# Another order of the same instructions in an attention step on three engines

### What does this kernel compute?

```python
scores = einsum('bhtd,bhsd->bhts', Q, K) / scale            # retention
ret = einsum('bhts,bhsd->bhtd', scores * Dmask, V)
x = layernorm(x + (norm(ret) * gamma + beta) * swish(x @ Wg + bg) @ Wo + bo)
attn = softmax(einsum('bhqd,bhkd->bhqk', q, k) / sqrt(Hd))  # cross attention to ctx
x = layernorm(x + (attn @ v) @ o_w.T + o_b)
# router: softmax over 4 languages, 8 experts, top 2; then the experts
top_p, top_i = top_k(softmax(x @ router_w.T + router_b + 0.1 * expert_weights), 2)
x = layernorm(x + sum_k(top_p_k * expert(top_i_k, x)))
```

### What was edited?

Instructions change places within the lists of three engines; each list holds the same instructions as before. On TensorE, `score_trans(b4, 0)` goes ahead of `back(T0, oT_x)`, the ranks go behind the value and gate projections, and `score_trans(b4, 1)` goes behind the tail transposes. On ScalarE, the row write goes behind the four query copies and the copy of `oT_ret`, `ret_ln` and `ret_rstd` go ahead of `gate_e`, and `exps(1)` goes behind the copy of the tail. On VectorE, the softmax and the routing operations are reordered, and the reciprocal and the product that make `tail[:, 1]` go behind the additions to `values_pad` and `gl`.

```diff
--- before.py
+++ after.py
@@ -581,32 +581,29 @@
                         last = nc.tensor.transpose(MB[:, S:2 * S], rows_b6[:, r, 0, 0:D], ident_sb[:])
                     last.then_inc(norm_trans, 1)
 
+                if on(b4):
+                    score_trans(b4, 0)
                 if on(b5):
                     wait(pe, oT_x_ready, b5 + 1)
                     back(T0, oT_x, x_back)
-                if on(b4):
-                    score_trans(b4, 0)
 
                 if on(b0) or on(b3) or on(b6):
                     wait(pe, x1T_ready, upto(b3))
                     wait(pe, x2T_ready, upto(b6))
                     if not (on(b3) or on(b6)):
                         wait(pe, qk_ready, 5 * upto(b1))
-                    if batch(i - 2) is not None and batch(i - 2) < NB - 1:
-                        rank(batch(i - 2))
                     if on(b0):
                         wait(pe, ld_xT[b0 % 2], 16 * (b0 // 2 + 1))
                         mm(MB[:, V:V + D], xT[b0 % 2][:], W["Wv"], start=True, stop=True)
                         last = mm(MB[:, GL:GL + D], xT[b0 % 2][:], W["Wg"], start=True, stop=True)
+                    if batch(i - 2) is not None and batch(i - 2) < NB - 1:
+                        rank(batch(i - 2))
                     if on(b3):
                         wait(pe, ld_ctxT[b3 % 2], 16 * (b3 // 2 + 1))
                         last = mm(MB[:, VX:VX + D], ctxT[b3 % 2][:], W["v_w"], start=True, stop=True)
                     if on(b6):
                         last = mm(MB[:, LG:LG + NR], x2T[:], wr_sb[:], start=True, stop=True)
                     last.then_inc(proj_v, 1)
-
-                if on(b4):
-                    score_trans(b4, 1)
 
                 if on(b3):
                     wait(pe, ret_n_ready, upto(b2))
@@ -629,6 +626,7 @@
                         last = nc.tensor.transpose(MB[:, S:2 * S], tail[:, 1, :], ident_sb[:])
                     last.then_inc(tail_trans, 1)
                 if on(b4):
+                    score_trans(b4, 1)
                     score_trans(b4, 2)
                 if on(b2) or on(b5):
                     wait(pe, tailT_ready, tails(i))
@@ -750,10 +748,6 @@
                     wait(act, xs_trans, 4 * b4 + u + 1)
                     act.activation(p_exp[:, u, :], ST[u][:], ACT.Exp, scale=SCALE).then_inc(x_exp, 1)
 
-                def query_groups(groups):
-                    for g in groups:
-                        act.activation(qg[:, g, :], MB[:, 0:S], ACT.Copy, scale=mask_cols[:, g:g + 1]).then_inc(qk_ready, 1)
-
                 def key_groups(groups):
                     for g in groups:
                         act.activation(kxg[:, g, :], MA[:, S:2 * S], ACT.Identity, scale=mask_cols[:, g:g + 1],
@@ -767,23 +761,21 @@
                     wait(act, x1o_ready, b3)
                     act.activation(x1n[:], res[:, 0, :], ACT.Identity, scale=res_rstd[:, 0:1],
                                    bias=res_shift[:, 0:1]).then_inc(x1_ready, 1)
+                if on(b1):
+                    wait(act, proj_qk, b1 + 1)
+                    wait(act, ret_scores, 4 * b1)
+                    act.activation(kT[:], MB[:, S:2 * S], ACT.Copy).then_inc(qk_ready, 1)
+                    for g in range(G):
+                        act.activation(qg[:, g, :], MB[:, 0:S], ACT.Copy, scale=mask_cols[:, g:g + 1]).then_inc(qk_ready, 1)
+                if on(b2):
+                    wait(act, ret_pv, b2 + 1)
+                    act.activation(oT_ret[:], MA[:], ACT.Copy).then_inc(oT_ret_ready, 1)
                 if on(b6):
                     rows_b6, r = row_slot(b6)
                     n = b6 // R4
                     wait(act, row_sent[n % 3], sent(n - 3))
                     act.activation(rows_b6[:, r, :, 0:D], res[:, 1:2, :].to_broadcast([S, 2, D]), ACT.Identity,
                                    scale=res_rstd[:, 1:2], bias=res_shift[:, 1:2]).then_inc(row_ready, 1)
-
-                if on(b1):
-                    wait(act, proj_qk, b1 + 1)
-                    wait(act, ret_scores, 4 * b1)
-                    act.activation(kT[:], MB[:, S:2 * S], ACT.Copy).then_inc(qk_ready, 1)
-                    query_groups(range(2))
-                if on(b2):
-                    wait(act, ret_pv, b2 + 1)
-                    act.activation(oT_ret[:], MA[:], ACT.Copy).then_inc(oT_ret_ready, 1)
-                if on(b1):
-                    query_groups(range(2, G))
                 if on(b5):
                     wait(act, x_pv, b5 + 1)
                     act.activation(oT_x[:], T0[:], ACT.Copy).then_inc(oT_x_ready, 1)
@@ -793,31 +785,28 @@
                         act.activation(x1T[:], MB[:, 0:S], ACT.Copy).then_inc(x1T_ready, 1)
                     if on(b6):
                         act.activation(x2T[:], MB[:, S:2 * S], ACT.Copy).then_inc(x2T_ready, 1)
-                if on(b1):
-                    wait(act, gl_ready, gl_steps(b1))
-                    act.activation(gate_e[:], gl[:, (b1 - 6) % 8, 0:D], ACT.Exp, scale=-1.0).then_inc(gate_e_ready, 1)
                 if on(b2):
                     wait(act, ret_mv_ready, b2 + 1)
                     act.activation(ret_ln[:], ret_mv[:, 1:2], ACT.Ln, bias=eps_ret).then_inc(ret_ln_ready, 1)
-                if on(b4):
-                    exps(0)
                 if on(b2):
                     wait(act, ret_ln_ready, b2 + 1)
                     wait(act, ret_n_ready, b2)
                     act.activation(ret_rstd[:], ret_ln[:], ACT.Exp, scale=-0.5).then_inc(ret_rstd_ready, 1)
                 if on(b1):
+                    wait(act, gl_ready, gl_steps(b1))
+                    act.activation(gate_e[:], gl[:, (b1 - 6) % 8, 0:D], ACT.Exp, scale=-1.0).then_inc(gate_e_ready, 1)
+                if on(b4):
+                    exps(0)
+                if on(b1):
                     wait(act, gate_e_ready, b1 + 1)
                     act.activation(gate_l[:], gate_e[:], ACT.Ln, bias=one).then_inc(gate_l_ready, 1)
-                if on(b1):
                     wait(act, gate_l_ready, b1 + 1)
                     wait(act, gate_s_ready, b1 - 1)
                     act.activation(gate_r[b1 % 2][:], gate_l[:], ACT.Exp, scale=-1.0).then_inc(gate_r_ready, 1)
-                if on(b4):
-                    exps(1)
+                if batch(i - 2) is not None and batch(i - 2) < NB - 1:
+                    gate_pair(batch(i - 2))
                 if batch(i - 1) is not None and batch(i - 1) < NB - 1:
                     gate_exp(batch(i - 1))
-                if batch(i - 2) is not None and batch(i - 2) < NB - 1:
-                    gate_pair(batch(i - 2))
                 if on(b3):
                     wait(act, proj_x, b3 + 1)
                     act.activation(qxT[:], MA[:, 0:S], ACT.Identity,
@@ -828,12 +817,13 @@
                     act.activation(tailT[:, two, :].rearrange("p k s -> p (k s)"), MB[:, two.start * S:two.stop * S],
                                    ACT.Copy).then_inc(tailT_ready, 1)
                 if on(b4):
-                    exps(2)
+                    exps(1)
                 if on(b1):
                     wait(act, ret_scores, 4 * (b1 + 1))
                     wait(act, ret_last_ready, b1)
                     act.activation(ret_raw[:], SC[J - 1][:], ACT.Copy).then_inc(ret_raw_ready, 1)
                 if on(b4):
+                    exps(2)
                     exps(3)
                 if on(b2) or on(b5):
                     wait(act, res_mv_ready, upto(b2) + upto(b5))
@@ -1034,32 +1024,22 @@
                                            res_rstd[:, before].unsqueeze(2), ALU.mult, ALU.mult).then_inc(shift_ready, 1)
                 if on(b4):
                     softmax_max(1)
-                if n2 is not None:
-                    one_hot(n2)
-                if n2 is not None:
-                    one_hot_sum(n2)
-                if on(b4):
                     softmax_sub(0)
+                    softmax_max(2)
+                    softmax_max(3)
                     softmax_sub(1)
-                    softmax_max(2)
                 if on(b2):
                     wait(dve, ret_back, b2 + 1)
                     v.bn_stats(ret_stats[:], heads(MA[:], 0, DH)).then_inc(ret_stats_ready, 1)
-                if on(b4):
-                    softmax_max(3)
+                if n2 is not None:
+                    one_hot(n2)
                 if on(b2):
                     wait(dve, ret_stats_ready, b2 + 1)
                     v.bn_aggr(ret_mv[:], ret_stats[:]).then_inc(ret_mv_ready, 1)
-                if on(b5):
-                    wait(dve, x_back, b5 + 1)
-                    v.reciprocal(den_r[:].unsqueeze(2), heads(T0[:], DH, DH + 1)).then_inc(den_ready, 1)
                 if on(b4):
                     softmax_sub(2)
-                if on(b5):
-                    wait(dve, den_ready, b5 + 1)
-                    wait(dve, tail_trans, tails(i - 1))
```

(45 more changed lines are left out.)

### Where does the old version spend its time?

How to read it: one execution, slowest core, us unless ns; L and a number is a source line. 1 busy time by engine, 2 the same in 40 slices (tenths; PEclk the granted TensorE clock), 3 DMA queues, 4 the chain that set the end, 5 groups by cost and what they waited for, 6 DMA issues and landing times. The chain is left out here.

```text
span 611.2 us, 18069 instructions
## 1 busy us (share of the span) xinstructions
PE 497.6 (81%) x5343; PEld 396.8 (65%) x5344; DVE 452.0 (74%) x1475; ACT 428.5 (70%) x1288; POOL 329.7 (54%) x508
## 2 busy tenths in 40 slices
PE   3779999889889989989988988566789999999600
PEld 2456766666666656666656665444689999999500
DVE  2478888988998998998898898873535666665266
ACT  2478888888888788888878886664726666656426
POOL 1444344345545645554555555323757777787760
PEclk9699999999999999999999999995879999999955
DMA  6470000000100100010001000002222222222082
GB/s 222 148 289 20 10 11 19 11 11 19 38 19 18 32 25 18 19 32 24 20 19 37 19 18 17 17 24 53 81 61 65 68 70 68 66 59 77 26 309 103
DMA packets 30953, 34.58 MB, mean 57 GB/s; under 512 B 5608, under 2 KB 24300, under 8 KB 30496
## 3 DMA queue, kind: packets, MB, share of 16 engines
q1 hardware_dynamic: 26496, 25.07, 13.5%
q0 software_dynamic: 4384, 8.60, 4.2%
HBM read 22.49 MB, written 11.61 MB: 56 GB/s over the span
## 5 line engine op out<-in xcount | busy, mean ns | idle before, releaser
L875 ACT ACTIVATE hT<-bank,w_cur 128x128 f32<-128x128 f32 x284 | 80.8, 373 | 60.7 <-PE bank L668 60.6
L751 ACT ACTIVATE y_all<-bank 128x512 f32<-128x512 f32 x128 | 77.4, 605 | 22.2 <-PE bank L529 19.5
L1011 DVE TENSOR_REDUCE mx<-bank 128x4 f32<-128x512 f32 x128 | 86.5, 679 | 4.0 <-PE bank L519 3.9
L1404 POOL DMA_INDIRECT y_by_token<-y_sb,y_ids x71 | 76.6, 1079 | 19.8 <-issue 15.7
L668 PE MATMUL bank<-xtT,w_cur 128*128 128x128 f32 x568 | 80.4, 288 | 4.8 <-DVE xtT L1222 4.3
L1017 DVE TENSOR_TENSOR y_all<-bank,mx 128x512 f32<-128x512 f32 x128 | 82.8, 668 | 0.0
L529 PE MATMUL bank<-ident_sb,y_all 128*128 128x128 f32 x512 | 77.9, 275 | 4.4 <-ACT y_all L751 3.6
L677 PE MATMUL bank<-w_sb,hT 128*128 x568 | 77.1, 281 | 0.7 <-ACT hT L875 0.7
L1007 DVE TENSOR_TENSOR y_all<-bank,y_all 128x512 f32<-128x512 f32 x96 | 62.4, 685 | 20.4 <-PE bank L519 20.4
L668 PEld LDWEIGHTS bank<-xtT,w_cur 128*128 128x128 f32 x568 | 73.9, 203 | 5.3 <-DVE xtT L1222 4.5
L1366 POOL TENSOR_TENSOR ret_m<-ret_n,gate_mul 128x128 f32<-128x128 f32 x32 | 14.6, 456 | 113.7 <-DVE ret_n L1066 113.7
(11 more groups left out here) (155 smaller groups left out, 1073.6 us busy)
## 6 DMA issues: line engine op xcount, KB each, us to landing
xt<-rows_by_expert SPq DMA_DIRECT2D x71, 65.0 KB
y_all<-y_by_token SPq DMA_DIRECT2D x16, 256.0 KB, 5.6
w1b_sb<-in_w1b SPq DMA_DIRECT2D x1, 2576.0 KB, 10.2
xT<-in_x_T SPq DMA_DIRECT2D x32, 64.0 KB, 2.4
ctxT<-in_ctx_T SPq DMA_DIRECT2D x32, 64.0 KB, 2.9
w_sb<-in_w SPq DMA_DIRECT2D x1, 2048.0 KB, 8.1
out<-y_all SPq DMA_DIRECT2D x8, 256.0 KB, 2.0
x_all<-in_x SPq DMA_DIRECT2D x1, 1536.0 KB, 6.5
```

The lines of the kernel that those rows point to most:

```text
L751: act.activation(p_exp[:, u, :], ST[u][:], ACT.Exp, scale=SCALE).then_inc(x_exp, 1)
L875: act.activation(hT[r % HSLOT][:, c, :], UP[r % USLOT][:, c * TILE:(c + 1) * TILE], ACT.Gelu, bias=w1_cur[r][:, F + c:F + c + 1]).then_inc ...
L1011: v.tensor_reduce(mx[:, G * j:G * j + G], SC[j][:].rearrange("p (g s) -> p g s", g=G), AX.X, ALU.max).then_inc(x_max, 1)
L1404: g.indirect_dma_start(y_rows, bass.IndirectOffsetOnAxis(ap=y_ids[r][:, 0:1], axis=0), y_sb[r][:], None, bounds_check=NOWHERE - 1, oob_is_ ...
```

### How long did it take before?

| what | value |
|---|---|
| time, median of 3 runs | 615.83 us (615.41 to 617.68) |
| profiled execution: its time / its span | 613.02 us / 611.2 us |
| TensorE matmul, weight load: busy | 497.6 us, 396.8 us |
| VectorE, ScalarE, GpSimd: busy | 452.0, 428.5, 329.7 us |
| a step that has `n1`: value matmuls start at | 199.99 us, the next ones at 211.80 us |
| a step that has `n2` | 211.80 us to 224.75 us |
| a plain step behind it | 224.75 us to 236.61 us |

### What happened to the run time?

The edit saved 4.5% of the run time.

The kernel after takes 587.25 us (median of four executions, 586.63 to 593.63) against 616.44 us for the kernel before on the same chips. The ratio is 0.9554 (95% interval 0.9494 to 0.9613): 29 us faster.

The account below looks back on a forecast made before the run. It took TensorE and VectorE, each nearly 89% busy, as the bound, so only waits could go; 1.0 us per four steps, 8 us of 615.83 us over eight groups, gave 608 us, range 599 to 617 us.

Parts of the forecast that it names:

- VectorE's wait for the scores: Attention steps: the decay products' wait for the retention scores, 17.8 us or 0.6 us a step, would be filled by moved work.
- TensorE's wait for `oT_x`: Attention steps: this wait, 8.7 us over 30 steps or 0.3 us a step, would go, a score transpose standing ahead.
- Its bound from idle time: Attention steps: neither order can gain more than TensorE's and VectorE's idle time, about 1.3 us of some 12 us.
- the step that failed first: VectorE: with reciprocal and tail product (0.26, 0.28 us) moved, `ret_n`, the last softmax subtraction and retention scores come about 0.6 us earlier.
- a late tail product: TensorE would wait for it before the tail transpose: 0.2 us in plain steps, some 0.8 us where destinations are formed.
- score transpose 1, moved behind the tail: Moving a score transpose behind the tail adds its ScalarE exponential to the chain before the cross scores; no separate size given.
- a step with destinations no gain: Routing steps that form destinations would fall by nothing, against 0.3 to 0.4 us for a plain step.
- The sum: Whole attention part: 1.0 us gained per four steps, over eight such groups 8 us of 615.83 us.
- TensorE's wait for the copy of `oT_ret`: Attention steps: this wait, 22.8 us, would stay, as the work ahead of that copy is about as long as before.

### Why was the prediction wrong: a gain that needed two chains at once?

The main cause of the measured 29 us is that TensorE's list and the lists of VectorE and ScalarE were shortened together ahead of the retention scores. TensorE's new list alone (with the two exponentials on ScalarE that it needs) brought 2.8 us (613.58 us) and the new lists of the other two alone 3.0 us (613.34 us); both together bring 29 us, 0.92 us in each plain step (11.46 to 10.54 us). Before, TensorE came to the cross projections at 5.84 us of a step, and VectorE ended the last softmax subtraction at 6.37 us, just ahead of the retention scores at 6.46 us: whichever half is left old holds the other. TensorE's half is the wait for `oT_x` ahead of the transposes (0.29 us of a step, none after) and score transpose 1, which moved behind the tail (0.65 us when put back).

- **Where the gain lies.** The prediction put it ahead of the retention scores, by `ret_n` and the last softmax subtraction coming earlier, and out of VectorE's wait for the scores. The place was right, and TensorE's wait for `oT_x` went, as it said. The wait was right only in part: over twenty steps the wait for the scores fell by 6.2 us (10.2 to 4.0), while two that it did not name went altogether, that of the statistics for TensorE's transposes of `oT_ret` (8.0 us) and that of `ret_n` for `ret_rstd` (5.0 us). Its bound from idle time, about 1.3 us a step, held: 22.77 us over 20 steps are 1.14 us a step.
- **How much earlier: the step that failed first.** It expected `ret_n` and the last subtraction 0.6 us earlier, because the reciprocal and the tail product (0.26 and 0.28 us) would no longer stand ahead of them; they came 1.07 and 1.08 us earlier, and the scores 0.96. In the kernel before it was not these two that held `ret_n`: VectorE had done both and stood idle for 0.22 us, until ScalarE's `ret_rstd` came (241.74 us, `ret_n` at 241.97 us), so by that trace taking them away alone would have made this wait longer. `ret_rstd` came 1.08 us earlier, 0.43 us of it because the statistics were aggregated earlier, with a softmax maximum of 0.67 us no longer in front of that, and the rest because `ret_rstd` no longer stood behind `gate_e` and exponential 0. Put back there alone, this 0.20 us instruction costs 0.45 us a step (600.40 us). The prediction had no term for ScalarE here. The reciprocal and the product do count in the new order: put back into the kernel after they cost 0.79 us a step (11.33 us), not 0.54, as the reciprocal, which VectorE now reaches 0.43 us earlier, then stands idle for 0.58 us until TensorE has transposed `oT_x` back.
- **Costs that did not come.** It charged 0.2 us in plain steps and 0.8 us in routing steps for a late tail product. In the plain step after, that product ended 6.32 us into the step, and the tail transposes began at 6.57 us, right behind the scores; TensorE did not wait. The four VectorE instructions from the end of the last subtraction to that of the product took 1.03 us, and the scores ended 1.35 us behind that subtraction. In a step with destinations (203.31 us) the product ended at 7.45 us and its transpose began at 7.51 us, 0.17 us behind the first tail transpose as in the plain step, so the 0.8 us did not come either.
- **A cost that was a gain.** It held that score transpose 1, moved behind the tail, burdens the chain to the cross scores. Put back alone, it cost 0.56 us a step (11.10 us): ahead of the cross projections it delays them by 0.65 us (its own 0.46 us and a wait for exponential 0), while behind the tail TensorE has time for most of it: with the transpose put back, TensorE stands idle there for 0.29 us, until the tail's copy comes.
- **Routing steps.** It gave a step with destinations no gain. Such a step with the one behind it lost 2.93 us at three of six places (24.83 to 21.90 us). 1.84 us of this is the 0.92 us of every step, twice. Of the other 1.1 us, 0.9 is a VectorE product of 4 elements a partition that no longer waits for GpSimd: moved alone in the kernel before, it brought 0.9 us a pair and 612.52 us. The last 0.2 us stays open.
- **The sum.** It came to 1.0 us per four steps; the twenty steps give 4.6 us per four.

TensorE's wait for the copy of `oT_ret`, which the prediction said would stay, stayed: 22.1 us over the attention part, 22.8 us before. It is TensorE's one large wait that is left.

What is not shown: how the 0.92 us divides among all the single moves. Three of them put back one by one cost 0.45, 0.56 and 0.79 us, 1.80 us in all and twice the gain, as must be where any one of them can hold the same start.

### What carries over to other kernels?

When an instruction is released by two chains that arrive at the same moment, an edit of one chain shows little of the gain (here 2.8 or 3.0 us of 29); find both arrival times in the timeline, and change both before judging either. Before you credit a step with the length of an instruction that leaves its way, look at what the next one waited for: here it was another engine. And cost an instruction in an in-order list by what it waits for in the new order, not by its own length: 0.54 us of work held back 0.79 us a step. Follow the small instructions of engines that are not the limit, as one of 0.20 us on ScalarE was worth 13 us.

### What did the hardware show that was not expected?

VectorE and GpSimd held each other up. In the kernel before, VectorE's product of the second gates (both inputs in SBUF, 4 elements a partition) took 1.2 us in all six routing steps, each time begun 0.08 to 0.09 us after GpSimd's decay product had begun, and ended 0.02 to 0.03 us after that one ended; moved away it took 0.17 us. In two of the other kernels it began later behind GpSimd's product: 0.15 to 0.16 us in the kernel before with TensorE's new list, and 0.39 to 0.42 us in the kernel after with score transpose 1 put back. There it took 1.14 to 1.15 and 0.88 to 0.91 us, and again ended 0.02 to 0.03 us after GpSimd's. So its end followed that product's, whenever it began. The profile counts this as busy time of VectorE: of its 88.9 us from 200 to 300 us some 2 us, two such products, were waiting. In the kernel after (timeline of one routing step, GpSimd and VectorE):

```profile
212.79 1.36 POOL L1370 TENSOR_TENSOR y_all<-ret_raw,y_all 128x512 f32<-128x512 f32 x1 [1.71 <-ACT ret_raw L824]
212.82 0.15 DVE L977 TENSOR_TENSOR row_buf<-g_exp,row_buf 128x4 f32<-128x4 f32 x1
```

At four of six places it ran in 0.15 or 0.16 us although its record starts 0.02 to 0.04 us behind GpSimd's, and GpSimd's operation took 1.33 to 1.36 us in place of 1.28; at the other two (0.03 and 0.04 us behind) it took 1.26 and 1.28 us, and the step and the next one together 1.0 us more. Which engine gets ahead does not show in these starts.

The Trainium skill's page "SBUF — State Buffer", section "Who interferes with whom", states that a VectorE instruction with two SBUF inputs contends with a GpSimd instruction that reads SBUF, and that the order of issue decides which of the two blocks. The traces agree: begun 0.08 us or more behind GpSimd's product, VectorE's product lasted to that one's end each time, 1.2 us in place of 0.17 us where it began 0.08 us behind; at 0.02 to 0.04 us the recorded starts do not tell which of the two was issued first.
